# Packed places and TensorE register arithmetic in a graph network's matrix build

**Profiler page.** How to read it: one execution, slowest core, us unless ns; L and a number is a source line. 1 busy time by engine, 2 the same in 40 slices (tenths; PEclk the granted TensorE clock), 3 DMA queues, 4 the chain that set the end, 5 groups by cost and what they waited for, 6 DMA issues and landing times. The chain is left out here.

```text
span 2389.2 us, 44840 instructions
## 1 busy us (share of the span) xinstructions
PE 1868.7 (78%) x8937; PEld 1123.0 (47%) x8938; DVE 1394.6 (58%) x3761; ACT 934.7 (39%) x2303; POOL 558.4 (23%) x631
## 2 busy tenths in 40 slices
PE   3466666985996499798577988898999998855984
PEld 2344443543554355454344545554555555543543
DVE  8677775005203600177676888888888888844006
ACT  2066663000100100032015777777777777711000
POOL 1000000000000100000115565656565555510001
PEclk7676667997998799899797999999999999977997
DMA  2000002554103300322235666666666656585714
GB/s 87 4 0 0 0 0 85 169 186 152 54 21 122 119 22 29 100 90 66 97 113 145 175 179 173 179 176 180 176 181 177 181 170 184 152 277 158 222 49 146
DMA packets 227812, 286.29 MB, mean 120 GB/s; under 512 B 23849, under 2 KB 192113, under 8 KB 227764
## 3 DMA queue, kind: packets, MB, share of 16 engines
q1 hardware_dynamic: 186499, 147.61, 20.4%
q0 software_dynamic: 41280, 138.31, 19.5%
HBM read 224.80 MB, written 61.02 MB: 120 GB/s over the span
## 5 line engine op out<-in xcount | busy, mean ns | idle before, releaser
L1470 PE MATMUL edge_ps_d<-edge_w,edge_attr 65*128 65x512 f32 x880 | 447.5, 633 | 87.5 <-DMA edge_attr<-attr_t 85.9
L1449 POOL DMA_INDIRECT edge_kv<-kv,edge_src_now x440 | 464.9, 1057 | 201.5 <-issue 105.6
L780 PE MATMUL agg_sums<-first_adj,agg_parts 128*128 x2400 | 418.5, 337 | 64.1 <-DVE agg_parts L734 64.1
L780 PEld LDWEIGHTS agg_sums<-first_adj,agg_parts 128*128 128x128 f16 x2400 | 236.1, 99 | 247.6 <-issue 83.3
L1470 PEld LDWEIGHTS edge_ps_d<-edge_w,edge_attr 65*128 65x128 f32 x880 | 159.3, 199 | 237.1 <-issue 233.5
L1578 DVE SCALAR_TENSOR_TENSOR edge_prod<-edge_ps_q,all_q_scale,edge_kv 128x256 f32<-128x256 f32 x440 | 202.9, 481 | 95.0 <-DMA edge_kv<-kv,edge_src_now 89.3
L1521 ACT ACTIVATE edge_d_kv<-edge_ps_d 128x512 f32<-128x512 f32 x440 | 233.4, 600 | 40.0 <-PE edge_ps_d L1470 39.4
L1496 PE MATMUL edge_ps_m<-edge_message,edge_hot 128*128 128x256 f32 x880 | 220.4, 395 | 5.1 <-DVE edge_message L1591 5.1
L1496 PEld LDWEIGHTS edge_ps_m<-edge_message,edge_hot 128*128 128x128 f32 x880 | 176.6, 201 | 83.5 <-issue 62.7
L594 ACT ACTIVATE first_adj<-build_part 128x1200 f32 x136 | 159.3, 1171 | 116.3 <-PE build_part L626 105.9
L1601 DVE TENSOR_TENSOR edge_total<-edge_total,edge_ps_m 128x256 f32 x440 | 181.9, 413 | 30.4 <-PE edge_ps_m L1496 29.8
(11 more groups left out here) (259 smaller groups left out, 1955.7 us busy)
## 6 DMA issues: line engine op xcount, KB each, us to landing
adj_copy<-first_adj SPq DMA_DIRECT2D x8, 2500.0 KB, 9.9
second_adj<-adj_copy SPq DMA_DIRECT2D x6, 2500.0 KB, 10.1
edge_attr<-attr_t SPq DMA_DIRECT2D x440, 32.5 KB
edge_dst_all<-dst_place SPq DMA_DIRECT2D x110, 128.0 KB, 3.9
agg_t<-agg_staged SPq DMA_DIRECT2D x64, 200.0 KB, 1.9
agg_raw<-x SPq DMA_DIRECT2D x75, 128.0 KB, 2.1
gcn_agg<-agg_t SPq DMA_DIRECT2D x75, 128.0 KB, 2.2
edge_kv<-kv,edge_src_now POOLq DMA_INDIRECT x440, 4.4
```

The costliest lines, as they stand in the source:

```text
L780: last = nc.tensor.matmul(ps[:, par, h, 0:CHUNK], parts[:, s, part, h * P:(h + 1) * P], adj[:, s, bass.ds((j * 2 + par) * CHUNK, CHUNK)], ...
L1449: nc.gpsimd.indirect_dma_start(kv[:, k, :], None, io["kv"], bass.IndirectOffsetOnAxis(ap=src_now[:, k:k + 1], axis=0), bounds_check=NODES_ ...
L1470: nc.tensor.matmul(ps_d[:, k % G, :], attr[:, k, :], w[:, :], start=True, stop=True).then_inc(multiplied, 1)
```

**Old kernel.**

| what | value |
|---|---|
| time, median of 3 | 2395.19 us (2390.6 to 2397.35) |
| profiled execution: its time, its span | 2390.82 us, 2389.2 us |
| granted TensorE clock over the span, share of full speed | 0.879 |
| TensorE busy (matmul) | 1868.7 us, 78% |
| VectorE busy | 1394.6 us, 58% |
| ScalarE busy | 934.7 us, 39% |
| GpSimd busy | 558.4 us, 23% |

**Computes.**

```python
def _gcn_layer(x, W, b, src, dst, norm, num_nodes):
    h = x @ W
    msg = h[src] * norm[:, None]              # norm = dinv[src] * dinv[dst]
    agg = jax.ops.segment_sum(msg, dst, num_segments=num_nodes)
    return agg + b

def _L1_gnn_ref(h, relvectors, ...):
    msg = h[edge_src] + relvectors[edge_rel]
    red = jax.ops.segment_sum(msg, edge_dst, num_segments=h.shape[0])
    return _gru_cell(red, h, ...)
```

**Modification.** Each group's six slot numbers are packed into one integer, four bits each, and TensorE takes one out before each matmul with a shift, a mask and a multiplication. Two window bases are packed into one integer, nine bits each, and VectorE and ScalarE unpack them. The histogram's places are packed four to an integer, five bits each. The loops of the build take four batches a turn, with one register load for all four. The peak over partitions is a TensorE matmul of the broadcast peaks with the identity and a VectorE maximum over the row. Two iotas move from later scopes into `prepare`.

```diff
+SLOT_BITS = 4
+SLOT_PACK = 1 << SLOT_BITS
+BASE_BITS = 9
+BASE_PACK = 1 << BASE_BITS
+HIST_BITS = 5
+HIST_PACK = 1 << HIST_BITS
...
 # prepare, gpsimd
-            nc.gpsimd.iota(region[:, :], pattern=[[0, BUILD_GROUPS // 2], [REGION_COLS, 2]], base=0,
...
+            nc.gpsimd.iota(keep["key_of"].rearrange("p (c t) -> p c t", t=2), pattern=[[1, BUILD_COLS], [0, 2]], base=1,
+                           channel_multiplier=0, allow_small_or_imprecise_dtypes=True).then_inc(iotas, 1)
+            nc.gpsimd.iota(keep["partition"][:, :], pattern=[[0, 1]], base=0, channel_multiplier=1,
...
-            scale.on_pool(nc, pool)
 # prepare, vector
+            own(nc.vector.tensor_copy(hist_at[:, :, :, :].rearrange("o b r k -> o b (r k)")[:, :, 0:HIST_REG],
+                                      win_e[0:1, :].rearrange("o (b g k) -> o b g k", b=10, k=HIST_GROUP)[:, :, :, 0]))
+            above = hist_at[:, :, :, 3]
+            for k in (2, 1, 0):
+                to = hist_packed[:, :, :] if k else hist_i[:, :].rearrange("o (b r) -> o b r", r=3)
+                own(nc.vector.scalar_tensor_tensor(to, above, float(HIST_PACK), hist_at[:, :, :, k], ALU.mult, ALU.add))
+                above = hist_packed[:, :, :]
...
-            own(nc.vector.tensor_scalar(keep["base"][:, :], base[:, :], float(BUILD_W), None, ALU.mult))
+            own(nc.vector.scalar_tensor_tensor(keep["base"][:, :], in_pairs[:, :, 1], float(BASE_PACK), in_pairs[:, :, 0],
+                                               ALU.mult, ALU.add))
...
+            above = by_group[:, :, BUILD_GROUP - 1]
+            for k in range(BUILD_GROUP - 2, -1, -1):
+                to = packed[:, :] if k else keep["offset"][:, :]
+                own(nc.vector.scalar_tensor_tensor(to, above, float(SLOT_PACK), by_group[:, :, k], ALU.mult, ALU.add))
+                above = packed[:, :]
...
 # PowerScale
-    def on_pool(self, nc, pool):
-        pool.wait_ge(self.peaked, 1)
-        nc.gpsimd.partition_all_reduce(self.top[:, :], self.peak[:, :], P, bass.bass_isa.ReduceOp.max).then_inc(
-            self.topped, 1)
+    def on_tensor(self, nc, pe, ident):
+
+        pe.wait_ge(self.peaked, 1)
+        nc.tensor.matmul(self.bank[:, 0:P], self.peak[:, :].broadcast_to([P, P]), ident, start=True,
+                         stop=True).then_inc(self.spread, 1)
 
     def on_vector(self, nc, dve, own):
-        dve.wait_ge(self.topped, 1)
+        dve.wait_ge(self.spread, 1)
+        own(nc.vector.reduce_max(self.top[:, :], self.bank[:, 0:P], axis=AX.X))
...
 # build_matrix
+    BODY = 4
...
+        def bases(engine, first, count):
+
+            _, packed = nc.values_load_multi_w_load_instructions(
+                keep["base"][0:1, bass.ds(first * (BATCH_GROUPS // 2), count * (BATCH_GROUPS // 2))], engines=[engine],
+                min_val=0, max_val=BASE_PACK * BUILD_WINDOWS,
...
+            return [nc.s_assert_within(
+                ((two >> (BASE_BITS * k)) & (BASE_PACK - 1)) * BUILD_W, 0, NODES_P - BUILD_W,
...
+                for two in packed for k in range(2)]
...
-            nc.gpsimd.iota(key_of[:, :, :], pattern=[[1, BUILD_COLS], [0, 2]], base=1, channel_multiplier=0,
-                           allow_small_or_imprecise_dtypes=True).then_inc(numbered, 1)
...
-            def batch(n, slot):
-                _, offsets = nc.values_load_multi_w_load_instructions(
-                    keep["offset"][0:1, bass.ds(n * BUILD_BATCH, BUILD_BATCH)], engines=[mybir.EngineType.PE],
...
+            def batch(n, slot, packed):
...
-                        last = nc.tensor.matmul(flat[:, bass.ds(offsets[k], BUILD_COLS)], row_hot[:, slot, k // 2, :, k % 2],
+                        last = nc.tensor.matmul(part[:, g % 2, bass.ds(place(packed[g], k % BUILD_GROUP), BUILD_COLS)], row_hot[:, slot, k // 2, :, k % 2],
...
+            def place(word, k):
+                return nc.s_assert_within(
+                    ((word >> (SLOT_BITS * k)) & (SLOT_PACK - 1)) * SLOT_COLS, 0, REGION_COLS - SLOT_COLS,
...
+            def body(first, count):
+                _, packed = nc.values_load_multi_w_load_instructions(
+                    keep["offset"][0:1, bass.ds(first * BATCH_GROUPS, count * BATCH_GROUPS)],
+                    engines=[mybir.EngineType.PE], min_val=0, max_val=SLOT_PACK ** BUILD_GROUP - 1,
...
+                for m in range(count):
+                    batch(first + m, m % 2, packed[m * BATCH_GROUPS:(m + 1) * BATCH_GROUPS])
...
-            with pe.Fori(0, BATCHES // 2) as i:
-                batch(i * 2, 0)
-                batch(i * 2 + 1, 1)
+            with pe.Fori(0, BATCHES // BODY) as i:
+                body(i * BODY, BODY)
+            body(BATCHES - BATCHES % BODY, BATCHES % BODY)
```

More of the change, by code:

```diff
@@ L131, in prepare @@
         win_e = sc.sb("win_e", [P, EDGE_STEPS])
-        places_i = sc.sb("places_i", [1, 3, EDGE_STEPS], I32)
+        places_i = sc.sb("places_i", [1, 2, EDGE_STEPS], I32)
+        hist_i = sc.sb("hist_i", [1, 10 * 3], I32)
         rows = sc.sb("rows", [ROWS, SEL_J, P], F16)
@@ L138, in prepare @@
         base = sc.sb("base", [1, BUILD_GROUPS])
-        region = sc.sb("region", [1, BUILD_GROUPS])
+        packed = sc.sb("packed", [1, BUILD_GROUPS])
+        hist_at = sc.sb("hist_at", [1, 10, 3, 4])
+        hist_packed = sc.sb("hist_packed", [1, 10, 3])
         number = sc.sb("number", [P, P, 2], F16)
@@ L152, in prepare @@
         sums = sc.ps("sums", [P, 8, 512])
-        scale = PowerScale(sc, keep["x_scale"][:, :])
+        scale = PowerScale(sc, keep["x_scale"][:, :], sums[:, 3, :])
         (loaded, edges_in, wts_in, x_loaded, iotas, bits, cast, bound, valued, angled, sine, cut_made, cut_split,
@@ L183, in _ @@
             sp.dma_start(io["src_row"], src_row[:, :]).then_inc(stored, 16)
-            sp.dma_start(io["edge_places"].rearrange("(o a) s -> o a s", o=1), places_i[:, 0:2, :]).then_inc(stored, 16)
+            sp.dma_start(io["edge_places"].rearrange("(o a) s -> o a s", o=1), places_i[:, :, :]).then_inc(stored, 16)
             sp.wait_ge(spotted, 2)
@@ L204, in _ @@
                            allow_small_or_imprecise_dtypes=True).then_inc(iotas, 1)
+            nc.gpsimd.iota(keep["key_of"].rearrange("p (c t) -> p c t", t=2), pattern=[[1, BUILD_COLS], [0, 2]], base=1,
+                           channel_multiplier=0, allow_small_or_imprecise_dtypes=True).then_inc(iotas, 1)
+            nc.gpsimd.iota(keep["partition"][:, :], pattern=[[0, 1]], base=0, channel_multiplier=1,
+                           allow_small_or_imprecise_dtypes=True).then_inc(iotas, 1)
             nc.gpsimd.memset(zero[:, :], 0.0).then_inc(iotas, 1)
             nc.gpsimd.memset(keep["ident"][:, :], 0.0).then_inc(iotas, 1)
-            pool.wait_ge(iotas, 8)
+            pool.wait_ge(iotas, 9)
             nc.gpsimd.affine_select(out=keep["ident"][:, :], in_=keep["ident"][:, :], compare_op=ALU.not_equal,
                                     fill=1.0, base=0, pattern=[[-1, P]], channel_multiplier=1).then_inc(iotas, 1)
-            scale.on_pool(nc, pool)
         @block.vector
@@ L274, in _ @@
                                            ALU.add).then_inc(kept_e, 1)
-            nc.vector.tensor_scalar(places_i[:, 2, :], win_e[0:1, :], float(RELS), None, ALU.mult).then_inc(kept_e, 1)
+            nc.vector.memset(hist_at[:, :, :, :], 0.0).then_inc(kept_e, 1)
             nc.vector.scalar_tensor_tensor(spots[:, :, 0], late[:, :], float(P), lo_ps, ALU.mult,
@@ L281, in _ @@
                                            ALU.add).then_inc(kept_e, 1)
-            dve.wait_ge(iotas, 9)
+            dve.wait_ge(iotas, 10)
+            own(nc.vector.tensor_copy(hist_at[:, :, :, :].rearrange("o b r k -> o b (r k)")[:, :, 0:HIST_REG],
[5 more added lines that the diff above has]
+                above = hist_packed[:, :, :]
             by_four = lambda a: a[:, :].rearrange("p (g k) -> p g k", k=HIST_GROUP)
@@ L323, in _ @@
             own(nc.vector.tensor_copy(base[:, 1:], by_group[:, 0:BUILD_GROUPS - 1, BUILD_GROUP - 1]))
-            own(nc.vector.tensor_scalar(keep["base"][:, :], base[:, :], float(BUILD_W), None, ALU.mult))
+            in_pairs = base[:, :].rearrange("o (m t) -> o m t", t=2)
+            own(nc.vector.scalar_tensor_tensor(keep["base"][:, :], in_pairs[:, :, 1], float(BASE_PACK), in_pairs[:, :, 0],
+                                               ALU.mult, ALU.add))
             own(nc.vector.tensor_tensor(by_group, by_group, base[:, :].unsqueeze(2).broadcast_to(
@@ L327, in _ @@
             own(nc.vector.scalar_tensor_tensor(win_b[:, :], win_b[:, :], 1.0, win_b[:, :], ALU.min, ALU.add))
-            own(nc.vector.scalar_tensor_tensor(
-                keep["offset"][:, :].rearrange("o (g k) -> o g k", k=BUILD_GROUP), by_group, float(SLOT_COLS),
-                region[:, :].unsqueeze(2).broadcast_to([1, BUILD_GROUPS, BUILD_GROUP]), ALU.mult, ALU.add))
+            above = by_group[:, :, BUILD_GROUP - 1]
[3 more added lines that the diff above has]
```

(116 more changed lines are left out.)

3 lines of the change are left out of this document (removed).

**Forecast.** The prediction took no engine as full in the build, with VectorE's own order setting the pace once TensorE's load shortened. Savings of 20 (build) + 9 (iota) + 10 (peaks) = 39 us gave 2356 us, range 2332 to 2380.

**After the run.** The kernel now needs 2.6% more time.

The changed kernel takes 2458.31 us (median of 4), the kernel before 2392.89 us: a ratio of 1.026, 95% interval 1.024 to 1.028. It is slower. The profiled execution's span is 2456.5 us against 2389.2.

The account below looks back on a forecast made before the run.

Parts of the forecast that it names:

- the build of the matrix: Build of the adjacency matrix: a shorter register load against added unpacking, put at 20 us less in all.
- the price of a register instruction: TensorE in the build: 37 ns each, one or two more a matmul, 0.2 to 0.4 us a group.
- Hidden behind the clearing matmuls: TensorE in the build: the unpacking's 0.2 to 0.4 us a group partly hidden behind the four clearing matmuls.
- No engine is full: Build: no engine full, as TensorE stops before each batch to load 24 places, 1.62 us; VectorE has least slack.
- The shorter load: TensorE in the build: one load of 16 words replaces four of 24, 46 us off, at most 40 coming through.
- VectorE's own order would set the pace: Build: with TensorE's load shortened, VectorE's order sets the pace, so at most 40 us of its waits can go.
- The rival named: Build: three unhidden register instructions a matmul add 91 us against 46 + 19 saved, ending at 2421 us; slower 0.05.
- The side savings: Outside the build's groups: 9 us from the iota at the build's start and 10 us from the two peaks.
- The build's first one-hot: Start of the build: VectorE's first one-hot waits for the iota; about 9 us go.
- VectorE sets the pace: Histogram: VectorE sets the pace, and its added small operations eat what the shorter load gives.
- The two peaks: Peak over partitions: VectorE's GpSimd waits of 6.30 and 5.82 us give way to about 1 us; 10 us go.

**Why the prediction was wrong.**

The prediction was 39 us less, 2356 us, with the build of the matrix 20 us shorter. The changed kernel takes 2458.31 us, 65 us more than the 2392.89 us before, and its build is 80.6 us longer.

**The main cause.** Taking six places out of one integer puts 11 plain register instructions into TensorE's own instruction stream for each group of six matmuls, beside the six fused ones that were there. TensorE's sequencer runs them one after another, and the weight loads stand apart by as much: 0.22 us of idle time lie before each of the last five of a group, ended by no other engine. Their spacing rose from 0.114 us, where the kernel before ran fastest, to 0.33 us, and the time of a group from 1.89 to 2.48 us. With the packing of the build's places undone and everything else of the change kept, the kernel took 2383.93 us against 2458.31; with that packing alone put into the kernel before, it took 2479.94.

**The step that failed: the price of a register instruction.** The prediction took 37 ns, the duration that the trace records for one, and expected "one or two more, 0.2 to 0.4 us a group, partly hidden behind the four clearing matmuls". The number of instructions was right: 11 / 6 = 1.8 a matmul. The price was not: in a kernel with one plain instruction a matmul the weight loads lie 0.224 us apart, with none 0.114, so it holds the sequencer for about 0.11 us, three times its recorded length. In the trace of the changed kernel the plain instructions are recorded with 36 ns, and in the 680 places where one follows another they start 97 ns apart. What the sequencer needs between two instructions stands in no duration. Eleven of about 0.1 us are 1.1 us a group, not 0.2 to 0.4.

**Hidden behind the clearing matmuls: only for one of six.** The weight load of a group's first matmul follows the clearing without a gap. Five gaps of 0.22 us in each group lie after it, where nothing hides them.

**"No engine is full": misread.** Register instructions, waits and branches are not counted as busy. In the kernel before, from one group's first clearing load to the next took TensorE 1.09 us where nothing held it up (200.58 to 201.67 us), and before the first of these it stood for 2.35 us between two batches, 1.62 us of it the load of 24 places. That is 4 x 1.09 + 2.35 = 6.7 of the 7.6 us of a batch. So the engine with 66% busy in the build had an estimated 0.9 us of slack a batch. The change added some 4.4 us a batch in plain instructions, 44 of 0.1 us, and took 1.35 us of loading off; of these 3 us more, 2.4 came out in time (80.6 us over 34 batches).

**The shorter load: right, and too small.** The prediction put 46 us off TensorE for the load and let at most 40 of them come through. With one word a group and no unpacking (a kernel that puts a group's six products at nearly one place) it took 2353.38 us, 31 us less than with 24 places loaded a batch. In that kernel VectorE waits only 5.8 us for TensorE, as the prediction said VectorE's own order would set the pace. The packed form got these 31 us and gave back 105 in unpacking (2458.31 - 2353.38).

**The rival named.** The prediction's way to the other side was three unhidden instructions a matmul, 0.67 us a group and 2421 us in the end, with a chance of 0.05 for slower. It had the right mechanism at the same price of 37 ns, with three instructions a matmul where 1.8 came, and it took the whole 46 us of the load off again. That it comes nearer is luck in part.

**The side savings: right in kind, 14 us (7.2 + 4.7 + 2.2) expected as 19.** The build's first one-hot starts 7.2 us sooner, not 9, since the preparation ends 2.2 us later. VectorE's last one-hot of the histogram ends 0.5 us later (90.58 against 90.05 us). From there to the histogram's end it takes 3.9 us instead of 2.8: with the unpacking of its places, 44 matmuls of the histogram take 3.4 us on TensorE instead of 2.5. The last 0.5 us lie behind that. So the prediction's "VectorE sets the pace" held in the histogram's loop and not at its end.

The two peaks gave 4.7 and 2.2 us, not 10 together. The wait for the peak fell from 6.30 and 5.82 to 0.64 us, but after the second peak the next stage began only some 4 us after the scale was known. The store of keys and values, which landed 2.3 us after the scale, was then the last thing out; this was read from the trace and not tried. What GpSimd's wait was made of, in the kernel before: the instances of its configuration changes before the peaks and before the build's iota, then pieces of the timeline.

```profile
L486 POOLq MODIFY_POOL_CONFIG  x6: 11/37/37, 6.8 to 1242.6; - x6
```

```profile
L518 POOLq MODIFY_POOL_CONFIG  x2: 11/11/11, 103.2 to 103.3; - x2
```

```profile
584.80 0.38 POOL L486 PARTITION_ALL_REDUCE gcn_top<-gcn_peak  x1 [6.03 <-issue]
...
1248.54 0.38 POOL L486 PARTITION_ALL_REDUCE qkv_top<-qkv_peak  x1 [5.94 <-issue]
```

Its operation took 0.38 us, after 6.03 and 5.94 us in which it stood idle behind a change of its configuration. The iota at the start of the build stood behind one as well, 7.0 us from 103.3 to 110.28. The Trainium skill, "GPSIMD Engine Reference", section "2.1 Instruction dispatch", puts about 6 us on the first call of a freshly loaded GpSimd kernel; the trace of the kernel before agrees, with 6.03 and 5.94 us before the two peaks.

**The clock, the strongest other reading, does not carry it.** The granted clock in the build fell from 0.69 to 0.50. But with one plain instruction a matmul it was 0.50 as well, and that build was 70 us shorter. Nor did the matmuls themselves become much longer: the mean was 346 ns in the changed kernel and 334 ns in the kernel before, whose group by line, 124 to 382 us, is this:

```profile
L626 PE MATMUL build_part<-build_col_hot,build_row_hot 128*128 128x200 f16 x792 | 140.1, 334 | 0.0
```

In the kernel before, matmuls of 200 columns recorded with 368 ns, at the lower level, followed one another every 0.166 us (starts at 202.08, 202.24, 202.41 and 202.58 us), half of the 0.33 us now, so the array could have gone twice as fast even at 1.2 GHz. The Trainium skill, "TensorE: Matmul & The Clock Gate", section "Back-to-back issue gap", gives N / 1.2 ns as the isolated gap of a matmul of N columns at that level, by estimate 167 ns for 200; the trace agrees, with 0.166 us.

**What to carry to other kernels.**

Price register arithmetic on an engine by the distance from one instruction to the next on its sequencer, not by the duration in the trace, and ask first how much of the engine's period its sequencer already takes: busy shares do not show it. Moving work from a load before a batch into the stream between its matmuls pays only if it costs less there: here a load of ready places, 67 ns a word, was cheaper than the one or two plain instructions of about 0.1 us each that a matmul then needed in its place. Where a change is a bundle, undo its parts one by one: here all the other parts together were worth 9 us (3 to 13 by the interval), and the packing of the build's places cost 74.

**What was not expected of the hardware.**

- A plain register instruction on TensorE, a shift or a mask, is recorded with 32 to 36 ns and holds its sequencer for about 0.1 us (97 ns from one to the next in the changed kernel; 0.11 us of spacing for one more a matmul).
- A register load on TensorE goes by the word: 24 words 1.62 us, 16 words 1.11 us, four words 0.33 us.
- The granted clock stood at 0.50, the lower level, through the whole build of the changed kernel and of the one with one plain instruction a matmul, though TensorE issued matmuls throughout. With 24 ready places loaded a batch it was 0.66 to 0.69 on average, and 0.71 with no unpacking.
